# Six stages of a graph network in one block, each stage's first graphs started in the last steps of the one before

## The chip, the cores and the metric

The kernel runs on one core of a Trainium2 chip. The metric is the device time of one execution in microseconds, the median of three runs; lower is better. A profiled execution of the same program gives the rows that are read here.

## What is computed

There are 64 graphs of 128 nodes with 384 features, in fp32. Four modules follow one another, and two of them have two layers, so that six stages each read all 64 graphs from DRAM and write all 64 back. Cut to what matters:

```
h = resnorm(x  + digcn(x,  adj, L0))       # stage 1
h = resnorm(h  + attention(h, adj, L1))    # stage 2: 12 heads, adj added to the scores
r = h
h = exp_gnn(h, adj, L2[0])                 # stage 3
h = resnorm(r + exp_gnn(h, adj, L2[1]))    # stage 4
r = h
h = digcn(h, adj, L3[0])                   # stage 5
out = resnorm(r + digcn(h, adj, L3[1]))    # stage 6

digcn: a = softmax(h hT / sqrt(384)) * adj; a = a / sum(a)
       ctx = upper(a) (h WlT + bl) + diag(a) (h WsT + bs) + lower(a) (h WrT + br)
       relu(layernorm(ctx) * gamma + beta)
exp_gnn: u = masked sum of left and right bilinear forms of h; e = exp(u) * adjT
       ctx = eT (h WT + b) / row sums; relu(layernorm(ctx) * a + b)
```

## The kernel before

A stage is a function (`digcn`, `exp_gnn`, `attention`) that allocates its tiles, opens a block of its own with one program for each engine, and closes it. The block's end is a meeting point of all engines: the next stage's first load, first wait and first matmul come after the last store of the stage has landed. So the six stages follow each other in time.

Inside a stage `steps` (L51) runs a body once per graph index c: some steps written out for the first graphs, a hardware loop of four graphs per round, then the last four graphs and the drain. A body holds operations of several graphs at once: in `digcn`, step c has the scores, the softmax and the three projections of graph c, the transposed weights and the context product of graph c-1, the normalisation of c-2, the residual and the second normalisation of c-3 and the store of c-4. Every engine works its program strictly in order, so the order in a body is the order of the work, and semaphores alone tie the engines together.

Products are made in fp32r from a high and a low half (`mm3`, L241 to L243: three matmuls for one). ACT copies the high half, POOL or DVE subtracts it from the whole. The weights are split in the same way: `load_weights` (L117) fetches the next stage's three or four matrices at the start of a stage, and `next_split` has ACT (L124) and POOL (L128) split one whole matrix (128 x 1152) in each of the steps 60, 61, 62 (and 63).

The bias of a projection enters as a matmul of a tile of ones with a 128 x 384 tile that holds the bias's high half in row 0, its low half in row 32, and zeros elsewhere (L342, L676, L1018): thirteen such tiles. `bias_hi` (L145) and `bias_lo` (L151) fill ten of them at the end of stage 1, one partition wide.

Names that the text uses: `z` (L473), mean and spread (L489, L503), `nmr` (L528) and `nmr2` (L542) are DVE's chain in `digcn` after the context product, with POOL's powers (L441, L450) between; `t` (L407) is ACT's normalised row and L456, L458 POOL's gain and shift of it; `o` (L416) the stage's result. In `attention`, `xTl` (L1146) is the low half of the transposed input, L1156 the scores with adj added, L1185 the last number that POOL's weighting of the 12 heads (L1110) waits for; `half_qk` makes the q or k half of two graphs in 27 matmuls and waits for `xTl` of both.

Of the kernel before, what the change touches and what calls it, by code (L numbers as in the profile page):

```python
# [3 lines left out]

# [44 lines left out]
def steps(eng, body, tail, head=1):  # L49

    for c in range(-head, 2 * U):  # L51
        body(0, c)
    with eng.Fori(U, LAST - U // 2 + 1, U // 2) as K:
        for c in range(U):
            body(K, c)
    for c in range(U + tail):
        body(LAST, c)


def program(nc, x_in, adj_in, w_in, bias_in, gain_in, out, scratch):  # L60
    ctx = ExitStack()
    with ctx:
        core = Core(nc, ctx, x_in, adj_in, w_in, bias_in, gain_in)

        digcn(core, 0, x_in, x_in, scratch[0], bias=0, gain=0, closing=True)
        attention(core, 1, scratch[0], scratch[1])
        exp_gnn(core, 2, scratch[1], None, scratch[2], gain=2, bias=5)
        exp_gnn(core, 3, scratch[2], scratch[1], scratch[3], gain=4, bias=6)
        digcn(core, 4, scratch[3], None, scratch[4], bias=7, gain=6, closing=False)
        digcn(core, 5, scratch[4], scratch[3], out, bias=10, gain=8, closing=True)  # L70
# [3 lines left out]
WEIGHTS = [(0, 3), (3, 4), (7, 3), (10, 3), (13, 3), (16, 3)]  # L74


class Core:


    def __init__(self, nc, ctx, x_in, adj_in, w_in, bias_in, gain_in):  # L80
        self.nc, self.ctx, self.sems, self.phases_with = nc, ctx, {}, {}
        self.adj_in, self.w_in, self.bias_in, self.gain_in = adj_in, w_in, bias_in, gain_in
        self.ident = self.sb("ident", [128, 128])
        self.upper = self.sb("upper", [128, 128])
        self.lower = self.sb("lower", [128, 128])
        self.lowtri = self.sb("lowtri", [128, 128])
        self.ones = self.sb("ones", [128, 128], fp32r)
        self.scalars = self.sb("scalars", [128, len(SCALARS)])
        self.bias = self.sb("bias", [128, NB, D], fp32r)
        self.gain = self.sb("gain", [128, NG, D])  # L90
        self.w_raw = self.sb("w_raw", [128, 4, KT, D])
        self.w_hi = self.sb("w_hi", [128, 2, 4, KT, D], fp32r)
        self.w_lo = self.sb("w_lo", [128, 2, 4, KT, D], fp32r)
# [12 lines left out]

    def load_weights(self, sp, n):
        first, count = WEIGHTS[n]  # L110
        for m in range(count):
            if n:

                before = [p for p in range(n) if m < WEIGHTS[p][1]]
                if before:
                    sp.wait_ge(self.sem(f"w_lo{m}"), len(before))
            sp.dma_start(self.w_raw[:, m], self.w_in[first + m]).then_inc(self.sem(f"w_loaded{m}"), 16)  # L117

    def uses(self, n, m):
        return sum(m < WEIGHTS[p][1] for p in range(n + 1))  # L120

    def split_hi(self, act, n, m):
        act.wait_ge(self.sem(f"w_loaded{m}"), 16 * self.uses(n, m))
        act.activation(self.w_hi[:, n % 2, m], self.w_raw[:, m], ACT.Copy).then_inc(self.sem(f"w_hi{m}"), 1)  # L124
# [14 lines left out]
FIRST, OTHERS = slice(0, 3), slice(3, NB)  # L139


def bias_hi(core, act, raw, rows):
    act.wait_ge(core.sem("bias_clear"), 1 if rows is FIRST else 2)
    for p in (0, LO_ROW):
        act.activation(core.bias[p:p + 1, rows], raw[p:p + 1, rows], ACT.Copy).then_inc(core.sem("bias_hi"), 1)  # L145


def bias_lo(core, dve, raw, rows):
    dve.wait_ge(core.sem("bias_hi"), 2 if rows is FIRST else 4)
    p = slice(LO_ROW, LO_ROW + 1)  # L150
# [3 lines left out]
def setup_sync(core, sp, raw):

    for p in (0, LO_ROW):
        sp.dma_start(raw[p:p + 1], core.bias_in.unsqueeze(0)).then_inc(core.sem("bias_loaded"), 16)
    core.load_weights(sp, 0)  # L160


def setup_gpsimd(core, pool):
# [14 lines left out]
    pool.memset(core.ones[:, :].bitcast(fp32), 1.0).then_inc(s("ones"), 1)  # L178


def setup_scalar(core, act, raw):

    act.wait_ge(core.sem("bias_loaded"), 2 * 16)
    bias_hi(core, act, raw, FIRST)
    for m in range(WEIGHTS[0][1]):
        core.split_hi(act, 0, m)


def setup_vector(core, dve, raw):
# [4 lines left out]
    for m in range(WEIGHTS[0][1]):  # L194
        core.split_lo(dve, 0, m)
# [1033 lines left out]
```

## Time and profile before

| | |
|---|---|
| runs, median (lowest to highest) | 3140.44 us (3139.67 to 3143.48) |
| profiled execution, its own time | 3142.52 us |
| its span, first to last instruction | 3140.8 us |
| mean granted TensorE clock | 0.969 |
| busy: PE, DVE, ACT, POOL | 93%, 78%, 53%, 73% |
| matmuls | 21504 |
| DMA queue of the kernel | 248.48 MB, 32.6% of 16 engines |

The span is cut by stage. A stage's steady part is read from how often one line of it repeats, and the joints between stages from PE's idle time, the granted clock and what the other engines still do there. TensorE's clock is granted at one of two levels, 2.4 GHz (1.0 in the rows) and 1.2 GHz (0.5).

### The profile page before, as it was taken

The numbers are of one execution on the slowest core, as the hardware profiler recorded it, in microseconds if no ns is written. First come the engines' busy times: TensorE is split into PE (matmuls) and PEld (weight loads), VectorE is DVE, ScalarE is ACT, GpSimd is POOL, SyncE is SP. The second block draws the span as 40 slices with busy tenths as digits, with TensorE's granted clock in tenths as the row PEclk, the third lists the DMA queues.
The fourth block names the chain that finished last, engine by engine and source line by source line (L and its number), as shares of the span: only waits on it lengthen the run. The fifth ranks groups of instructions, "written<-read, shape, count | busy, mean of one in ns | idle before, by whom it ended". The sixth has DMA issues, their size and how long they took to land. (4 is left out here: it accounts for less than half of the span.)

```text
span 3140.8 us, 77925 instructions
## 1 busy us (share of the span) xinstructions
PE 2911.3 (93%) x21504; PEld 2831.6 (90%) x21504; DVE 2450.8 (78%) x7049; ACT 1675.1 (53%) x4632; POOL 2296.9 (73%) x3234
## 2 busy tenths in 40 slices
PE   8999995999999987999995998995999997999998
PEld 8999994999999976999985888985999997999998
DVE  7999994777777764666674777775788887899998
ACT  4555554878878872444442444443444444455554
POOL 5777784888888884777774888886566666677777
PEclk9999997999999998999997999998999999999999
DMA  5333332222222213333323444442322221433332
GB/s 159 95 93 93 93 76 70 64 63 67 63 62 67 63 45 79 80 79 79 76 57 89 101 94 95 97 94 57 88 65 64 64 65 50 89 93 93 93 92 74
DMA packets 745377, 249.60 MB, mean 79 GB/s; under 512 B 603458, under 2 KB 742722, under 8 KB 745154
## 3 DMA queue, kind: packets, MB, share of 16 engines
q1 hardware_dynamic: 745284, 248.48, 32.6%
q8 instruction: 44, 0.72, 0.1%
q14 instruction: 49, 0.40, 0.0%
HBM read 172.79 MB, written 75.50 MB: 79 GB/s over the span
## 5 line engine op out<-in xcount | busy, mean ns | idle before, releaser
L242 PE MATMUL bank<-w_lo,xTh 128*128 128x384 f32 x2304 | 778.2, 338 | 0.0
L243 PE MATMUL bank<-w_hi,xTl 128*128 128x384 f32 x2304 | 777.2, 337 | 0.0
L241 PE MATMUL bank<-w_hi,xTh 128*128 128x384 f32 x2304 | 776.6, 337 | 0.0
L241 PE MATMUL bank<-xTh,w_hi 128*128 128x256 f32 x1728 | 497.6, 288 | 44.3 <-POOL xTl L751 42.2
L243 PE MATMUL bank<-xTh,w_lo 128*128 128x256 f32 x1728 | 491.8, 285 | 0.0
L242 PE MATMUL bank<-xTl,w_hi 128*128 128x256 f32 x1728 | 491.7, 285 | 0.0
L241 PEld LDWEIGHTS bank<-w_hi,xTh 128*128 128x128 f32 x2304 | 437.1, 190 | 0.0
L242 PEld LDWEIGHTS bank<-w_lo,xTh 128*128 128x128 f32 x2304 | 436.1, 189 | 0.0
L243 PEld LDWEIGHTS bank<-w_hi,xTl 128*128 128x128 f32 x2304 | 436.1, 189 | 0.0
L241 PEld LDWEIGHTS bank<-xTh,w_hi 128*128 128x128 f32 x1728 | 334.5, 194 | 45.9 <-issue 43.4
L407 ACT ACTIVATE t<-z,sm 128x384 f32<-128x384 f32 x192 | 136.3, 710 | 426.2 <-DVE sm L528 426.2
L1067 ACT ACTIVATE e<-a,hs 128x128 f32<-128x128 f32 x768 | 297.9, 392 | 114.0 <-DVE hs L1160 114.0
L434 POOL TENSOR_TENSOR eTl<-eT,eTh 128x256 fp32r<-128x256 f32 x192 | 178.8, 931 | 239.9 <-ACT eTh L396 239.9
L242 PEld LDWEIGHTS bank<-xTl,w_hi 128*128 128x128 f32 x1728 | 334.5, 194 | 0.0
L243 PEld LDWEIGHTS bank<-xTh,w_lo 128*128 128x128 f32 x1728 | 334.1, 193 | 0.0
L456 POOL TENSOR_TENSOR t<-t,gain 128x384 f32<-128x384 f32 x192 | 198.1, 1032 | 67.9 <-ACT t L407 60.3
L444 POOL TENSOR_TENSOR xTl<-xT,xTh 128x384 fp32r<-128x384 f32 x192 | 194.4, 1013 | 34.7 <-ACT xTh L400 34.7
L342 PE MATMUL bank<-bias,ones 128*128 128x384 f32 x576 | 211.9, 368 | 1.0 <-DVE hLl L532 0.8
L771 POOL TENSOR_TENSOR t<-t,gain 128x384 f32<-128x384 f32 x128 | 129.9, 1015 | 105.4 <-ACT t L726 105.4
L1110 POOL TENSOR_TENSOR e<-e,hs 128x384 f32<-128x384 f32 x256 | 204.0, 828 | 2.3 <-DVE hs L1185 2.3
L353 PE MATMUL bank<-xT 128*128 128x128 f32 x1152 | 161.7, 277 | 47.3 <-DVE xT L552 47.3
L458 POOL TENSOR_TENSOR t<-t,gain 128x384 f32<-128x384 f32 x192 | 193.7, 1009 | 15.1
(161 smaller groups left out, 8174.3 us busy)
## 6 DMA issues: line engine op xcount, KB each, us to landing
x<-scratch SPq DMA_DIRECT2D x1024, 48.0 KB, 2.3
scratch<-o SPq DMA_DIRECT2D x192, 192.0 KB, 2.3
res<-scratch SPq DMA_DIRECT2D x192, 192.0 KB, 2.4
adj<-adj SPq DMA_DIRECT2D x384, 64.0 KB, 2.0
scratch<-y SPq DMA_DIRECT2D x128, 192.0 KB, 1.9
x<-x SPq DMA_DIRECT2D x256, 48.0 KB, 2.3
res<-x SPq DMA_DIRECT2D x64, 192.0 KB, 2.4
x<-scratch SPq DMA_DIRECT2D x64, 192.0 KB, 3.1
```

Of the source, the lines that this page charges most:

```text
L241: pe.matmul(out, lhs[0], rhs[0], start=first, stop=False)
L242: pe.matmul(out, lhs[0], rhs[1], start=False, stop=False)
L243: return pe.matmul(out, lhs[1], rhs[0], start=False, stop=last)
L342: pe.matmul(bank[:, 0:D], core.ones[:, :], core.bias[:, bias + m], start=True, stop=False)
L353: last = pe.matmul(bS[:, 0:N], xT32[:, c % 2, kt], xT32[:, c % 2, kt], start=kt == 0, stop=kt == KT - 1)
L407: act.activation(t[:, (c - 2) % 2], z[:, (c - 2) % 2], ACT.Identity, bias=col(c - 2, NMR), scale=col(c - 2, RSTD)).then_inc(S("t"), 1)
L434: pool.tensor_tensor(eTs[1][:, :, :], eT[:, :, :], eTs[0][:, :, :].bitcast(fp32), ALU.subtract).then_inc(S("eT_lo"), 1)
L444: pool.tensor_tensor(xT[1][:, (c + 1) % 2], xT32[:, (c + 1) % 2], xT[0][:, (c + 1) % 2].bitcast(fp32), ALU.subtract).then_inc(S("xT_lo"), 1)
L456: pool.tensor_tensor(tt, tt, core.gain[:, gain], ALU.mult).then_inc(S("gained"), 1)
L458: pool.tensor_tensor(tt, tt, core.gain[:, gain + 1], ALU.add).then_inc(S("shifted"), 1)
L1067: last = act.activation(e[:, c % 2, i], a[:, i], ACT.Exp, bias=hs[:, c % 2, NM, i:i + 1], accum_out=hs[:, c % 2, ES, i:i + 1])
L1110: pool.tensor_tensor(ee, ee, m[:, RK, part].unsqueeze(2).to_broadcast([128, KT, N]), ALU.mult)\
```

## The change

All six stages run in one block. A stage is now three things: its tiles, a set of waits towards the stage before it, and for each engine a function that issues one step; PE's is cut in three parts. `run` strings them together: in the last eight steps of a stage (60 to 67, of which 64 to 67 are its drain) each engine issues the old stage's step and then the new stage's step c - 4, that is the new stage's run-up -4 to -1 beside the old graphs 60 to 63, and the new graphs 0 to 3 beside the drain. On PE the old and the new step alternate by parts. Twelve graphs instead of eight are written out ahead of the loop.

- The rings `x`, `res`, `adj`, `y`, `o` are shared by all stages; a new stage's first use of a slot waits for the old stage's last use of it (`slot_free`, `y_free`, `o_free`). A load of a graph that the stage before wrote waits for that graph's store (`in_dram`); that of graph 8 waits for the last two stores.
- The thirteen bias tiles become one 128 x 384 tile with all high rows and all low rows, and a bias product takes one column of `pick` (ones at the two rows of its bias), read as a 128 x 128 tile with step 0. The work that filled ten tiles at the end of stage 1 is gone.
- The weights of the next stage are loaded in step 4 and split in pieces of 128 x 384, two a step, in steps 6 to 10 (or 11); `w_raw` shares its place with `w_lo`.
- PSUM banks are dealt out anew so that neighbouring stages share fewer; gains are loaded in two parts.

The diff, cut to its core:

```diff
-def steps(eng, body, tail, head=1):
-
-    for c in range(-head, 2 * U):
-        body(0, c)
-    with eng.Fori(U, LAST - U // 2 + 1, U // 2) as K:
-        for c in range(U):
-            body(K, c)
-    for c in range(U + tail):
-        body(LAST, c)
+def run(eng, bodies):
+
+
+    for c in range(-HEAD_STEPS, U):
+        for part in bodies[0]:
+            part(eng, 0, c)
+    for body, following in zip(bodies, bodies[1:] + [None]):
+        for c in range(U, PROLOGUE):
+            for part in body:
+                part(eng, 0, c)
+        with eng.Fori(PROLOGUE // 2, LAST - U // 2 + 1, U // 2) as K:
+            for c in range(U):
+                for part in body:
+                    part(eng, K, c)
+        for c in range(2 * U):
+            for i, part in enumerate(body):
+                part(eng, LAST, c)
+                if following:
+                    following[i](eng, 0, c - HEAD_STEPS)
...
+    def bias_product(self, pe, out, m):
+
+        pe.matmul(out, self.pick[:, m:m + 1].to_broadcast([128, 128]), self.bias[:, :], start=True, stop=False)
...
     def next_split(self, eng, split, n, K, c):
 
-        if isinstance(K, int) and K == LAST and n + 1 < len(WEIGHTS) and 0 <= c < WEIGHTS[n + 1][1]:
-            split(eng, n + 1, c)
...
+        if isinstance(K, int) and K == 0 and n + 1 < len(WEIGHTS):
+            for piece in (2 * (c - 6), 2 * (c - 6) + 1):
+                if 0 <= piece < KT * WEIGHTS[n + 1][1]:
+                    split(eng, n + 1, piece // KT, piece % KT)
...
+    def slot_free(self, ring, K, c, slots=U):
+
+
+        if isinstance(K, int) and 2 * K + c < slots and self.prev and self.prev.kind != self.kind:
+            name, per = RINGS[self.prev.kind][ring]
+            return self.prev.sem(name), self.prev.upto(name, LAST, c, per=per)
+        name, per = RINGS[self.kind][ring]
+        return self.sem(name), self.upto(name, K, c - slots, per=per)
+
+    def in_dram(self, sp, K, c):
+
+        if self.prev and isinstance(K, int) and K == 0:
+            if c < 8:
+                sp.wait_ge(self.prev.sem(f"stored{c % 2}"), self.prev.moved("stored", 0, c, 2, 16))
+            elif c == 8:
+                for i in range(2):
+                    sp.wait_ge(self.prev.sem(f"stored{i}"), self.prev.moved("stored", LAST, U - 2 + i, 2, 16))
```

DVE's order where stage 1 ends and stage 2 begins. Before, stage 1's last steps end, the block closes, and stage 2's run-up and first scores follow:

```order
L528 SCALAR_TENSOR_TENSOR sm<-sm 128x1
L542 SCALAR_TENSOR_TENSOR sm<-sm 128x1
L151 TENSOR_TENSOR bias<-bias_raw,bias 1x3840
L497 SCALAR_TENSOR_TENSOR y<-t,res 128x384
L513 BN_STATS sm<-y 128x6
L522 BN_AGGR sm<-sm 128x2
L542 SCALAR_TENSOR_TENSOR sm<-sm 128x1
L300 UNCONDITIONAL_BRANCH
L1137 UNCONDITIONAL_BRANCH
L1146 TENSOR_TENSOR xTl<-bank,xTh 128x3x128 x4
L1156 SCALAR_TENSOR_TENSOR a<-bank,adj 128x384
```

In the change, step 64 on DVE (`_first` are stage 1's tiles, `_attn` stage 2's; L587 is `z`, L643 and L657 are `nmr` and `nmr2`, L1270 is the low half of x, L1280 the first scores of stage 2):

```order
L1270 TENSOR_TENSOR xTl_attn<-bank,xTh_attn 128x3x128
L587 SCALAR_TENSOR_TENSOR z_first<-bank,sm_first,selfp_first 128x384
L599 TENSOR_TENSOR eT_first<-bank,lower 128x128
L600 TENSOR_TENSOR eT_first<-bank,upper 128x128
L603 BN_STATS sm_first<-z_first 128x6
L612 SCALAR_TENSOR_TENSOR y<-t_first,res 128x384
L618 BN_AGGR sm_first<-sm_first 128x2
L628 BN_STATS sm_first<-y 128x6
L637 BN_AGGR sm_first<-sm_first 128x2
L643 SCALAR_TENSOR_TENSOR sm_first<-sm_first 128x1
L657 SCALAR_TENSOR_TENSOR sm_first<-sm_first 128x1
L1270 TENSOR_TENSOR xTl_attn<-bank,xTh_attn 128x3x128
```

The low half of stage 2's graph 3, which had nothing of stage 1 ahead of it, now stands behind ten operations of stage 1's drain.

POOL's order in step 65 and the start of 66 of the change (L578, L580 are gain and shift of stage 1, L1236 the weighting of the 12 heads of stage 2's first graph, L1254 its sums of scores):

```order
L561 TENSOR_TENSOR sm_first<-sm_first,scalars 128x1
L563 TENSOR_TENSOR sm_first<-sm_first,scalars 128x1
L570 TENSOR_TENSOR sm_first<-sm_first,scalars 128x1
L572 TENSOR_TENSOR sm_first<-sm_first,scalars 128x1
L578 TENSOR_TENSOR t_first<-t_first,gain 128x384
L580 TENSOR_TENSOR t_first<-t_first,gain 128x384
L1236 TENSOR_TENSOR e_attn<-e_attn,hs_attn 128x384 x4
L1254 TENSOR_TENSOR half_attn<-a_attn 128x768
```

Before, the weighting stood first in its step, behind the sums of scores of the graph before alone; now stage 1's powers, gain and shift of graph 63 come ahead of it.

POOL's order in one of the steps 6 to 11 of stage 1 in the change, where the weights of stage 2 are split:

```order
L203 TENSOR_TENSOR w_lo<-w_raw,w_hi 128x384 x2
L556 TENSOR_TENSOR eTl_first<-eT_first,eTh_first 128x256
L561 TENSOR_TENSOR sm_first<-sm_first,scalars 128x1
L563 TENSOR_TENSOR sm_first<-sm_first,scalars 128x1
L566 TENSOR_TENSOR xTl_first<-xT_first,xTh_first 128x384
```

Before, one `w_lo<-w_raw,w_hi 128x1152` stood in that place, in the steps 60 to 63.

## Rows read from the trace of the kernel before

**Rows 1.** Windows of ten steps in stages 1 to 5, in order.
```profile
core 0: us, PE busy (x) PEld busy (x) DVE busy (x) ACT busy (x) POOL busy (x), PEclk, DMA share, GB/s
100.00:170.50 70.50, 70.50 (x432) 70.50 (x431) 66.32 (x213) 38.45 (x90) 54.76 (x81) 1.00 0.39 94
800.00:902.40 102.40, 102.40 (x1093) 94.72 (x1092) 79.63 (x181) 82.37 (x322) 83.73 (x101) 1.00 0.22 64
1400.00:1468.30 68.30, 67.02 (x492) 65.42 (x492) 45.91 (x145) 28.18 (x66) 52.06 (x81) 1.00 0.37 79
1900.00:1974.00 74.00, 65.56 (x481) 63.97 (x480) 58.33 (x172) 33.41 (x72) 60.01 (x98) 1.00 0.43 97
2300.00:2370.50 70.50, 70.50 (x432) 70.50 (x431) 60.30 (x181) 33.31 (x81) 45.27 (x61) 1.00 0.29 65
```
**Rows 2.** Lines that PE issues once per graph; nanoseconds, then first and last start, us.
```profile
L1018 PE MATMUL bank<-bias,ones x59: 338/338/338, 534.8 to 1128.7; 128*128 128x384 f32 x59
L676 PE MATMUL bank<-bias,ones x61: 333/337/443, 1219.5 to 1631.1; 128*128 128x384 f32 x61
L676 PE MATMUL bank<-bias,ones x59: 335/337/525, 1707.2 to 2140.3; 128*128 128x384 f32 x59
L359 PE MATMUL bank<-ident,delta x63: 272/273/273, 2680.1 to 3117.4; 128*128 128x128 f32 x63
```
**Rows 3.** Timeline of PE: first matmuls of stages 1, 2, 6, and the last; start, duration.
```profile
12.70 0.55 PE L353 MATMUL bank<-xT 128*128 128x128 f32 x1 [12.70 <-DVE xT L552]
...
503.40 0.88 PE L1042 MATMUL bank<-ident,x 128*128 128x128 f32 x3 [26.91 <-DMA x<-scratch]
...
2670.46 0.77 PE L353 MATMUL bank<-xT 128*128 128x128 f32 x2 [14.82 <-DVE xT L552]
...
3128.30 0.52 PE L243 MATMUL bank<-hRh,eTl 128*128 128x384 f32 x1
```
**Rows 4.** Window of the first joint, from PE's last matmul of stage 1.
```profile
476.49:523.40 46.91, 16.45 (x123) 15.10 (x123) 14.84 (x25) 16.23 (x33) 9.78 (x11) 0.62 0.27 91
```
**Rows 5.** Timeline of ACT at the end of stage 1.
```profile
476.55 6.81 ACT L145 ACTIVATE bias<-bias_raw 1x3840 fp32r<-1x3840 f32 x2
```
**Rows 6.** Timeline of DVE: a drain step of stage 1, and stage 2's first graph.
```profile
471.50 0.61 DVE L473 SCALAR_TENSOR_TENSOR z<-bank,sm,selfp 128x384 f32<-128x384 f32 x1
...
475.74 0.16 DVE L542 SCALAR_TENSOR_TENSOR sm<-sm 128x1 f32<-128x1 f32 x1 [0.62 <-POOL sm L450]
...
518.06 0.56 DVE L1146 TENSOR_TENSOR xTl<-bank,xTh 128x384 fp32r<-128x384 f32 x1 [3.43 <-ACT xTh L1081]
...
526.20 0.17 DVE L1185 SCALAR_TENSOR_TENSOR hs<-hs 128x12 f32<-128x12 f32 x1
```
**Rows 7.** The page's costliest groups: stage 1's normalised row and its gain.
```profile
L407 ACT ACTIVATE t<-z,sm 128x384 f32<-128x384 f32 x192 | 136.3, 710 | 426.2 <-DVE sm L528 426.2
...
L456 POOL TENSOR_TENSOR t<-t,gain 128x384 f32<-128x384 f32 x192 | 198.1, 1032 | 67.9 <-ACT t L407 60.3
```
**Rows 8.** Timeline of POOL: weighting of the heads of stage 2's first graph.
```profile
526.45 3.19 POOL L1110 TENSOR_TENSOR e<-e,hs 128x384 f32<-128x384 f32 x4 [1.08 <-DVE hs L1185]
```
**Rows 9.** Window of the end of stage 2, from the last but one scores.
```profile
1157.47:1189.10 31.63, 23.09 (x216) 19.31 (x212) 17.45 (x41) 16.96 (x63) 25.61 (x31) 0.89 0.12 39
```
**Rows 10.** The page's costliest groups: a 128 x 384 subtraction on POOL.
```profile
L444 POOL TENSOR_TENSOR xTl<-xT,xTh 128x384 fp32r<-128x384 f32 x192 | 194.4, 1013 | 34.7 <-ACT xTh L400 34.7
```
**Rows 11.** Timelines of PE, POOL and DVE in a step of stage 1 with a split.
```profile
452.39 0.83 PE L353 MATMUL bank<-xT 128*128 128x128 f32 x6
...
461.21 0.83 PE L353 MATMUL bank<-xT 128*128 128x128 f32 x6
...
456.32 2.69 POOL L128 TENSOR_TENSOR w_lo<-w_raw,w_hi 128x1152 fp32r<-128x1152 f32 x1 [0.38 <-ACT w_hi L124]
...
457.00 2.42 DVE L497 SCALAR_TENSOR_TENSOR y<-t,res 128x384 f32<-128x384 f32 x1
```
**Rows 12.** Lines by shape, 2750 to 2950 us: weight load of a bias product.
```profile
L342 PEld LDWEIGHTS bank<-bias,ones 128*128 128x128 f32 x86 | 16.2, 188 | 0.0
```

More of the change, by code:

```diff
@@ L63, in program @@
         core = Core(nc, ctx, x_in, adj_in, w_in, bias_in, gain_in)
[L65 to L70, printed above, removed]
+        here, bank = core.arena, core.banks
@@ new lines, in program @@
+        first = digcn_tiles(here.beside(), "first")
+        exps = exp_tiles(here, "exp")
+        attn = attention_tiles(here.beside(), "attn")
+        last = digcn_tiles(here.beside(), "last")
+        core.bias_raw = here.beside().tile("bias_raw", [128, D])
+        d0 = digcn(core, None, 0, first, x_in, x_in, scratch[0], bias=0, gain=0, closing=True,
+                   banks=(bank[7], bank[1], bank[3], bank[2], bank[5], bank[4]))
+        a1 = attention(core, d0, 1, attn, scratch[0], scratch[1])
@@ new lines, in program @@
+        e2 = exp_gnn(core, a1, 2, exps, scratch[1], None, scratch[2], gain=2, bias=5)
+        e3 = exp_gnn(core, e2, 3, exps, scratch[2], scratch[1], scratch[3], gain=4, bias=6)
+        late = (bank[0], bank[3], bank[1], bank[2], bank[5], bank[6])
+        d4 = digcn(core, e3, 4, last, scratch[3], None, scratch[4], bias=7, gain=0, closing=False, banks=late)
+        d5 = digcn(core, d4, 5, last, scratch[4], scratch[3], out, bias=10, gain=2, closing=True, banks=late)
+        stages = [s.programs for s in (d0, a1, e2, e3, d4, d5)]
@@ L87, in __init__ @@
[L87 to L93, printed above, removed]
+        self.arena = Arena(nc, -(-nc.sbuf_base // 32) * 32, nc.sbuf_usable_end)
+        sb = self.arena.tile
@@ L111, in load_weights @@
         for m in range(count):
[L112 to L124, printed above, removed]
@@ L156, in setup_sync, with split_hi @@
[L156 to L159 removed]
+            sp.dma_start(self.w_raw[:, self.slot(n, m)], self.w_in[first + m])\
+                .then_inc(self.sem(f"w_loaded{m}"), 16)
+    def split_hi(self, act, n, m, kt):
+        i = self.slot(n, m)
+        act.wait_ge(self.sem(f"w_loaded{m}"), 16 * sum(m < w[1] for w in WEIGHTS[:n + 1]))
+        act.activation(self.w_hi[:, i, kt], self.w_raw[:, i, kt], ACT.Copy).then_inc(self.sem("w_hi"), 1)
@@ new lines, in scores @@
+    def scores(pe, K, c):
+        pe.wait_ge(S("qk"), T("qk", K, c + 1, per=2))
+        pe.wait_ge(S("a_parts"), T("a_parts", K, c - 1, per=R))
+        for ct in range(KT):
+            for r in range(R):
+                rows = slice(r * HEAD, (r + 1) * HEAD)
+                last = pe.matmul(banks[r][:, ct * N:(ct + 1) * N], qk[rows, c // 2 % 2, ct, c % 2],
+                                 qk[rows, c // 2 % 2, KT + ct, c % 2], start=True, stop=True)
+        last.then_inc(S("scores"), 1)
@@ new lines, in transpose_x, with first @@
+    def transpose_x(pe, K, c):
+        pe.wait_ge(S(f"loaded{c % U}"), B("loaded", K, c, U, 16))
+        pe.wait_ge(S("eT_parts"), T("eT_parts", K, c - 5, per=KT))
+        pe.wait_ge(S("xT_lo"), T("xT_lo", K, c - 1))
+        for kt in range(KT):
+            last = pe.transpose(bT[:, kt * N:(kt + 1) * N], x[:, c % U, kt * 128:(kt + 1) * 128], core.ident[:, :])
+        last.then_inc(S("xT_ps"), 1)
+    def first(pe, K, c):
+        if isinstance(K, int) and K == 0 and c == -2:
+            core.weights_ready(pe, n)
+        if ph.follows("d", K, c):
+            pe.wait_ge(*prev.every("hL_lo"))
+            pe.wait_ge(*prev.every("hR_lo"))
+            pe.wait_ge(*prev.every("eT"))
+        if ph.follows("d", K, c, at=1):
+            pe.wait_ge(*prev.every("z"))
+        if is_live(K, c):
+            scores(pe, K, c)
```

1737 lines of the change are left out of this document (889 added, 848 removed).

## The prediction

> **What bounds the kernel now.** I read the windows of steady steps first. In stages 1, 2 and 5 PE is busy for the whole window at a clock of 1.00, in stage 3 for 67.0 of 68.3 us; only stage 4 leaves it idle, 65.6 of 74.0 [rows 1]. So the steady part is PE's, and nothing that DVE, ACT or POOL do there costs time unless it reaches PE. Next I read how often a line that PE issues once per graph comes back: stage 6 (437.3 / 62) 7.05 us a graph, stage 2 (593.9 / 58) 10.24, stage 3 (411.6 / 60) 6.86, stage 4 (433.1 / 58) 7.47 [rows 2]. Stages 1 and 5 do stage 6's products. 64 graphs at these rates are 3 x 451.4 + 655.4 + 439.0 + 477.9 = 2926.5 us.
>
> The span is 3140.8 us, so 214.3 us are not steady work. PE starts at 12.7 and ends at 3128.8, which leaves 12.7 ahead and 12.0 behind it; stage 6 takes 3128.8 - 2670.5 = 458.3 from its first to its last matmul, 7.0 more than 64 graphs [rows 3]. These 31.7 us have no neighbour stage. The other 182.6 belong to the five joints, 36.5 each. Third, the timeline there: PE waits 26.9 us at the first joint, for a load that may only be issued when the block has closed, and 14.8 at the last [rows 3]. The rest of a joint is drain, run-up and clock: in the 46.9 us after stage 1's last matmul PE is busy for 16.5 at a granted clock of 0.62, so much of stage 2's run-up went at 1.2 GHz after the idle time [rows 4].
>
> **The change part by part.** The profiled time is 3142.52 us, 1.7 over its span and 2.1 over the median of the runs; the sum is made against the span, then moved by 1.7 and -2.1.
>
> *Removed.* With the blocks gone, PE has graphs 0 to 3 of the new stage beside the drain. Of each operation of a step either the old or the new stage has one, so a joint holds no more work than steady steps do. If every engine kept up, all 182.6 us would go, among them the 6.8 us in which ACT splits bias rows while `t` and `o` of the last graphs wait behind it [rows 5].
>
> *Joint 1 to 2, put back: 18 us.* The engines do the whole old step and then the new one, and this makes waits. (a) In steps 61 and 62 PE's transposes and the first q half need the low half of x, DVE's last operation of the step; DVE is busy for 66.3 of 70.5 us in stage 1 [rows 1], so it has no lead. I take 3 us. (b) In step 64 the second q half needs the low half of graph 3, behind ten operations of the drain. That chain, `z` to `nmr2`, takes 475.9 - 471.5 = 4.4 us today [rows 6], because DVE waits in it for POOL. With the subtraction and the first scores on DVE, 0.6 each [rows 6], PE is held to 5.6 us into the step; its own work ahead of that, the first scores behind their waits, fills 1.3. Cost 4.3. (c) In step 65 `z` of graph 63 stands behind DVE's whole block for stage 2's first graph, 526.4 - 518.1 = 8.3 us [rows 6], so it starts 12.7 us after step 64 did. POOL's weighting of the heads stands behind that graph's gain and shift: `z` to `nmr` 3.5, `t` 0.7, gain and shift 2.0 [rows 7], the first quarter of the weighting 0.8 [rows 8]: 19.7 us. PE's own work in step 64 after its wait I put at 6.6 us (a step of 10.2 without the output product, the transposes of weights and the weighted values, which have no graph yet), so it ends at 12.2; it waits some 2.3 for ACT's copies, has the scores of graph 1 done by 15.5, and then waits 4.2 for the weighting. Queued behind PE's wait are the next k half and the values, which ACT waits for. 2.3 + 4.2, and 2.7 until the order has settled: 9.2. (d) Waits of this length can lower the clock; I take 1.5.
>
> *Joint 2 to 3: 12 us.* From the last but one scores to PE's last matmul are 31.6 us today, with PE busy for 23.1 [rows 9]. Its 8.5 us of waiting are stage 2's own chain of softmax, weighting and output product. The order puts the new stage's products behind the transposes that wait in it, so they fill little of the 8.5; the clock there, 0.89 [rows 9], costs another 0.11 x 31.6 = 3.5.
>
> *Joints 3 to 4, 4 to 5, 5 to 6: 5, 7 and 6 us.* Old and new stage share a shape, or the new one is `digcn`, whose 30 projection matmuls of graph 0 cover the first drain of 4.4 us on DVE. The second shows: graph 0's weights, transposed and split, come after two chains on DVE and after gain and shift on POOL, 2.0 [rows 7]. I take one drain and 1 to 3 us of followers.
>
> Joints together: 48 us. Bounds: 15 (3 each, if what is put off hides beside PE's queue) and 88 (the 4.4 us of drain shown in each of four steps at five joints).
>
> *Weight splits: 13 us.* They move from the last steps to steps 6 to 11 and cost POOL two pieces of 1.01 us a step [rows 10] instead of one of 2.69 [rows 11]. POOL's busy time a step with them: stage 1 5.48 + 2.03 = 7.51 against 7.05, for 6 steps 2.8 us; stage 2 10.40 against 10.24, stage 3 7.24 against 6.86, stage 4 8.03 against 7.47, for 4.5 steps each 0.7, 1.7 and 2.5; stage 5 6.56, nothing [rows 1]. That is 7.7. The method gives today's split step 5.48 + 2.69 = 8.17, but one took 461.21 - 452.39 = 8.82 [rows 11], so I add 5 for order. Bounds 3 and 28 (the 1.8 us over a steady step that this one took, for each of 16 matrices). DVE's operation beside that split, `y`, took 2.42 us [rows 11] and ended with it. The Trainium skill, "SBUF — State Buffer", section "Who interferes with whom", has the reason: a DVE instruction with two inputs in SBUF is locked out for the whole of a POOL instruction that reads SBUF. The trace agrees (2.42 us beside 2.69). By that rule every one of the 24 split steps would hold DVE for up to one piece, 24 us instead of 13, and the time would be 3030.
>
> *At no cost.* Start: the bias work shrinks but the third matrix still lands last, 0 (-1 to 1). Bias products: as many as before, same columns. SP issues what it issued, old stores ahead of new loads; a load comes two to three steps ahead of its use, which hides the wait for a store. If that lead is gone, see the third rival. Loop rounds: one less per stage; steps are 7.05 in and out of loops, so 0.
>
> Sum: 2926.5 + 31.7 + 48 + 13 = 3019.2 of span; 3020.9 as profiled; **3019 us** as a median. That is 121 us less.
>
> **The rivals.**
> *The joints dissolve.* For it: each engine's work in a joint is that of steady steps, and PE is never more than a step ahead. Against: DVE's 66.3 of 70.5 us in stage 1 [rows 1] and stage 2's own chain. 2926.5 + 31.7 + 15 + 8 gives 2981.
> *The joints chain.* Old then new on every engine, each merged step shows the drain: 88 us and splits of 28. For it: 8.3 us of DVE's block between two drains. Against: the projections of graph 0 need little of it. 2926.5 + 31.7 + 88 + 28 gives 3074.
> *The loads come late.* SP is one queue; a store that waits for `o` holds the new stage's loads behind it, and PE keeps a wait like today's smallest, 14.8 [rows 3], at each joint: 74 us more, 3093. Against it: the rings are four deep. This is the case in which the change does not do what it says.
> *The broadcast column is slow to load: slower than before.* There are 768 bias products (three in each of three stages, one in each of three others, 64 graphs). Their weight load takes 188 ns now [rows 12]. With an operand of step 0 no row shows the price. If it were read at a quarter of the rate, 0.56 us more, PE would pay 430 us and the time would be 3449; it is slower than before from 128 / 768 = 0.17 us on. The Trainium skill, "TensorE: Matmul & The Clock Gate", section "LDWEIGHTS (loading the stationary operand)", says a load's time goes by its number of columns alone, which would make this zero; no run here shows it. From below, a gain is excluded: the load is hidden beside the matmul before it.
>
> **How the numbers follow.** The forecast, with joints of 30 to 75 us, gets 0.55; dissolved joints 0.17, chained ones 0.17, late loads 0.06, the slow column 0.04, and 0.01 for a tie by several of these. The likeliest gives 3019. The range runs from the dissolved joints with cheap splits (2926.5 + 31.7 + 15 + 3 = 2976, less a little for the start) to the chained ones with a margin: 2972 to 3088. Outside lie the slow column and most of the late loads. About 0.2% can be told from no change, some 6 us. All cases but the slow column and the tie are faster: 0.95, 0.01, 0.04.
>
> **What would show it.** In the profile after, PE has no wait over some 6 us between 13 us and the end; the granted clock's mean rises from 0.969 towards 0.99; graphs come every 7.05, 10.24, 6.86 and 7.47 us as before. The first joint has the longest waits, on DVE's low half of x in step 64 and POOL's weighting in step 65. Steps 6 to 11 of stages 1 to 4 are up to 1 us longer, those of stage 5 not. Wrong would be: a steady step that is longer (bias products), a wait for a load at a joint, or a joint 1 to 2 that costs no more than the last one.

## The result and the profile after

The changed kernel takes **3018.07 us** (median of 4 runs, 3017.17 to 3018.49) against 3141.01 (3139.67 to 3143.48) on the same chip: a ratio of 0.9607, 95% interval 0.9591 to 0.9624. The forecast was 3019, the range 2972 to 3088. The profiled execution took 3017.91 us, 1.8 more than its span.

From the page of the changed kernel, the span, the busy time, the granted clock in slices, and the shares of the chain that ended last:

```profile
span 3016.1 us, 75904 instructions
...
PE 2891.2 (96%) x21504; PEld 2810.0 (93%) x21504; DVE 2420.2 (80%) x7053; ACT 1664.3 (55%) x4667; POOL 2303.6 (76%) x3265
...
PEclk9999999999999999999999999999999999999999
...
PE 47%; DVE 19%; POOL 16%; issue 11%; ACT 5%; DVEq 1%; DMA 0%; ACTq 0%; POOLq 0%; SPq 0%
```

PE does the same 21504 matmuls and the mean clock is 0.992 (0.969 before). The chain can now be followed through the whole kernel: its shares add up to 99% of the span (14% before). Windows of ten steady steps in stages 1, 2, 3 and 4, as in [rows 1]:

```profile
100.00:170.90 70.90, 70.44 (x426) 70.02 (x426) 66.37 (x211) 38.23 (x90) 54.80 (x81) 1.00 0.38 91
700.00:801.40 101.40, 101.40 (x1091) 93.71 (x1091) 78.55 (x180) 82.41 (x322) 83.85 (x101) 1.00 0.22 65
1350.00:1418.50 68.50, 66.92 (x492) 65.36 (x490) 45.84 (x146) 28.22 (x65) 52.03 (x81) 1.00 0.36 77
1800.00:1873.20 73.20, 67.50 (x493) 65.80 (x492) 57.55 (x176) 35.28 (x75) 61.90 (x101) 1.00 0.43 99
```

Lines that PE issues once per graph, in the steady part of stages 1, 2 and 4 (nanoseconds, then first and last start), as in [rows 2]:

```profile
L488 PE MATMUL bank<-ident,delta_first x41: 272/273/273, 152.1 to 435.6; 128*128 128x128 f32 x41
...
L173 PE MATMUL bank<-bias,pick x45: 337/337/337, 648.8 to 1094.9; 128*128 128x384 f32 x45
...
L173 PE MATMUL bank<-bias,pick x41: 335/337/346, 1744.7 to 2037.4; 128*128 128x384 f32 x41
```

That is 283.5 / 40 = 7.09 us a graph in stage 1 (7.05 before), 446.1 / 44 = 10.14 in stage 2 (10.24) and 292.7 / 40 = 7.32 in stage 4. The 7.47 of the prediction for stage 4 before is a mean that starts at graph 2; the first three rounds of four graphs go faster there, at 6.8 to 7.3 us a graph. From graph 24 to graph 52 the same line of the kernel before gives

```profile
L676 PE MATMUL bank<-bias,ones x29: 335/337/525, 1869.2 to 2079.9; 128*128 128x384 f32 x29
```

210.7 / 28 = 7.53. Over these graphs stages 3, 5 and 6 stay within 0.02 of what they were.

With such lines the whole span can be cut in the same way for every kernel. A steady step is the mean from graph 24 to graph 52; the splits are the time from graph 4 to graph 24 beyond twenty steady steps; a joint is the time from graph 52 of a stage to graph 4 of the next beyond steady steps. Us:

| | before | change | forecast |
|---|---|---|---|
| 384 graphs at the steady steps | 2928.7 | 2912.1 | 2926.5 |
| start, end, stage 6's own | 31.0 | 31.9 | 31.7 |
| five joints | 183.2 | 47.7 | 48 |
| weight splits, steps 4 to 24 | -2.1 (the splits lie in the joints) | 24.5 | 13 |
| span | 3140.8 | 3016.1 | 3019.2 |

So the sum of the joints came out as worked out. Two terms did not, the steady steps by -14 and the splits by +11.5 us, and they nearly cancel.

The first joint. PE's waits from 440 to 530 us (line that waited, releaser: us in total, times, longest):

```profile
PE bank L1107 <- POOL e_attn L1236: 5.9, 1, 5.9
PE bank L375 <- DVE a_attn L1280: 4.6, 1, 4.6
PE bank L375 <- DVE xTl_attn L1270: 2.2, 1, 2.2
PE bank L1160 <- DVE xTl_attn L1270: 1.3, 1, 1.3
PE bank L1083 <- issue: 0.8, 1, 0.8
PE bank L1083 <- DVE z_first L587: 0.4, 1, 0.4
PE bank L1160 <- DMA x<-scratch: 0.3, 1, 0.3
PE bank L375 <- DVE oTl_attn L1266: 0.3, 1, 0.3
```

The four longest are waits that the prediction named; the 26.9 us for a load [rows 3] are gone. DVE in step 64 makes `z` first and the second low half of x ten operations later:

```profile
482.55 0.62 DVE L587 SCALAR_TENSOR_TENSOR z_first<-bank,sm_first,selfp_first 128x384 f32<-128x384 f32 x1 [2.68 <-PE bank L377]
...
486.81 0.16 DVE L657 SCALAR_TENSOR_TENSOR sm_first<-sm_first 128x1 f32<-128x1 f32 x1 [0.63 <-POOL sm_first L572]
488.11 0.56 DVE L1270 TENSOR_TENSOR xTl_attn<-bank,xTh_attn 128x384 fp32r<-128x384 f32 x1 [1.15 <-ACT xTh_attn L1210]
488.59 0.55 DVE L1280 SCALAR_TENSOR_TENSOR a_attn<-bank,adj 128x384 f32<-128x384 f32 x1
```

POOL in step 65 has the weighting of the heads behind powers, gain and shift of graph 63, while PE waits for it from 498.9 to 504.8:

```profile
499.25 0.19 POOL L561 TENSOR_TENSOR sm_first<-sm_first,scalars 128x1 f32<-128x1 f32 x1 [3.94 <-DVE sm_first L618]
...
502.16 1.00 POOL L580 TENSOR_TENSOR t_first<-t_first,gain 128x384 f32<-128x384 f32 x1
503.11 3.19 POOL L1236 TENSOR_TENSOR e_attn<-e_attn,hs_attn 128x384 f32<-128x384 f32 x4
```

In both long waits the clock fell to half, to 1.2 GHz, and stayed there for 6.8 us (windows: length, then PE busy, PEld, DVE, ACT, POOL, clock):

```profile
486.30:493.10 6.80, 3.82 (x18) 3.85 (x19) 4.79 (x10) 5.04 (x20) 3.19 (x4) 0.50 0.34 96
503.30:510.20 6.90, 5.42 (x26) 5.35 (x27) 4.34 (x9) 5.95 (x26) 5.82 (x6) 0.51 0.24 66
```

PE worked for 3.8 + 5.4 = 9.2 us in them. Half of that, 4.6 us, is my estimate of the price of the clock.

### The profile page after: what moved, and what is told of

It is laid out like the page before. It is cut to its first block, busy times and chain, and to the rows that moved or that the text cites. A ratio compares the mean times of both kernels' runs of the same rounds, so it can differ in the third digit from the quotient of the medians.

```text
span 3016.1 us, 75904 instructions
## 1 busy us (share of the span) xinstructions
PE 2891.2 (96%) x21504; PEld 2810.0 (93%) x21504; DVE 2420.2 (80%) x7053; ACT 1664.3 (55%) x4667; POOL 2303.6 (76%) x3265
## 4 chain that ended last, share of the span: by engine, by line
PE 47%; DVE 19%; POOL 16%; issue 11%; ACT 5%; DVEq 1%; DMA 0%; ACTq 0%; POOLq 0%; SPq 0%
PE bank L375 12%; PE bank L376 12%; PE bank L377 12%; POOL xTl_exp L871 3%; PE bank L479 3%; PE bank L173 2%; PE bank L1107 2%; POOL sm_exp L881 2%; POOL t_exp L891 2%; PE bank L1083 1%; PE bank L1149 1%; POOL eTl_exp L875 1%; ACT t_exp L848 1%; DVE sm_first L643 1%; POOL mask_exp L868 1%
## 5 line engine op out<-in xcount | busy, mean ns | idle before, releaser
L376 PE MATMUL bank<-w_lo,xTh_last 128*128 128x384 f32 x1152 | 389.2, 338 | 0.0
L375 PE MATMUL bank<-w_hi,xTh_last 128*128 128x384 f32 x1152 | 387.6, 336 | 0.0
L377 PE MATMUL bank<-w_hi,xTl_last 128*128 128x384 f32 x1152 | 385.7, 335 | 0.0
L1196 ACT ACTIVATE e_attn<-a_attn,hs_attn 128x128 f32<-128x128 f32 x768 | 298.0, 393 | 112.1 <-DVE hs_attn L1284 112.1
L375 PE MATMUL bank<-xTh_exp,w_hi 128*128 128x256 f32 x1152 | 326.5, 283 | 0.2 <-issue 0.2
L376 PE MATMUL bank<-xTl_exp,w_hi 128*128 128x256 f32 x1152 | 326.1, 283 | 0.0
L377 PE MATMUL bank<-xTh_exp,w_lo 128*128 128x256 f32 x1152 | 326.0, 283 | 0.0
L173 PE MATMUL bank<-bias,pick 128*128 128x384 f32 x768 | 277.6, 361 | 3.9 <-ACT eT_attn L1217 1.1
L377 PEld LDWEIGHTS bank<-xTh_exp,w_lo 128*128 128x128 f32 x1152 | 221.2, 192 | 0.0
L376 PEld LDWEIGHTS bank<-xTl_exp,w_hi 128*128 128x128 f32 x1152 | 221.1, 192 | 0.0
L1236 POOL TENSOR_TENSOR e_attn<-e_attn,hs_attn 128x384 f32<-128x384 f32 x256 | 204.2, 830 | 0.0
```

What stands on the lines that cost most here:

```text
L173: pe.matmul(out, self.pick[:, m:m + 1].to_broadcast([128, 128]), self.bias[:, :], start=True, stop=False)
L375: pe.matmul(out, lhs[0], rhs[0], start=first, stop=False)
L376: pe.matmul(out, lhs[0], rhs[1], start=False, stop=False)
L377: return pe.matmul(out, lhs[1], rhs[0], start=False, stop=last)
L1196: last = act.activation(e[:, c % 2, i], a[:, i], ACT.Exp, bias=hs[:, c % 2, NM, i:i + 1], accum_out=hs[:, c % 2, ES, i:i + 1])
L1236: pool.tensor_tensor(ee, ee, m[:, RK, part].unsqueeze(2).to_broadcast([128, KT, N]), ALU.mult)\
```

## The experiments

Five questions: what the overlap itself is worth, whether the first joint is a matter of order, what the splits cost and on which engine, whether their place matters, and why the steady steps changed.

**1. No overlap.** In the first run every engine issues the whole drain and then the run-up; in the second SP alone issues the first loads of the new stage earlier.

```diff
         for c in range(2 * U):
-            for i, part in enumerate(body):
+            for part in body:
                 part(eng, LAST, c)
-                if following:
-                    following[i](eng, 0, c - HEAD_STEPS)
+        for c in range(2 * U):
+            for part in following or ():
+                part(eng, 0, c - HEAD_STEPS)
```

> The overlap is undone and nothing else: at each joint every engine, SP too, issues the whole drain of the old stage and then the run-up of the new one; one block, shared rings, weight pieces and bias rows stay. Theory A, the steps side by side are what gained: the five joints of the change cost 46 us beyond steady work in its trace; those of the kernel before cost 182.6 with some 28 of weight splits in them, so some 150, of which closing and opening a block is a small part. Near 3113 us (3090 to 3130). Rival B, the meeting point of the block was the cost, and without it engines run ahead of each other by themselves: 3018 + at most 40, so 3060 or less.

> As the run without overlap, but SP alone issues the loads of the new stage's first four graphs beside the old graphs 60 to 63. Theory A: late loads are a part of a joint, some 8 us of each (26.9 at the first and 14.8 at the last was the wait of PE today, with drain in it), so 40 us less than without: 3073 (3050 to 3095); the rest, drain and run-up one after the other, stays. Rival B: the loads were the joint; then below 3035.

Measured: 3098.31 us (3097.28 to 3100.43) and 3061.48 (3060.81 to 3063.09). Theory A holds in both. PE's longest wait at the first joint is for a load in the first run, and in the second for work of ACT and DVE that starts late:

```profile
PE bank L1158 <- DMA x<-scratch: 13.4, 1, 13.4
```

```profile
PE bank L1160 <- DVE xTl_attn L1270: 11.2, 1, 11.2
```

The cut by stage adds up the parts of the change (joints and splits together, since the splits lay in the joints before): 181.1 us before, 155.7 without overlap, 117.1 with early loads, 72.2 with all. The block's end with its meeting point, the bias work and the moved splits were together worth 25 us (no run sets them apart), the early loads 39, the other engines side by side 45. No one of them is the change.

**2. The order at the first joint.** The attention body is cut in two; its first operations stand ahead of the old stage's step on ACT, DVE and POOL, and in a second run on POOL alone.

```diff
-    ph.programs = Programs(sync, (scores_and_turned, projections, context), scalar, gpsimd, vector)
+    ph.programs = Programs(sync, (scores_and_turned, projections, context),
+                           (nothing, scalar), (nothing, gpsimd), (nothing, vector))
...
-    ph.programs = Programs(sync, (first, middle, closing), scalar, gpsimd, vector)
+    ph.programs = Programs(sync, (first, middle, closing),
+                           (scalar_first, scalar), (gpsimd_first, gpsimd), (vector_first, vector))
```

> The change, but the attention body on ACT, DVE and POOL is cut in two, and at the first joint its first operations (copies of v, the output and x; low halves of output and x; weighting of the heads) stand ahead of the old stage's step instead of behind it. Theory A, terms (a), (b) and the weighting of (c) are order: of PE's waits of 1.29, 2.22, 4.56 and 5.88 us at this joint most go, and with them part of 14 us at half clock: 9 to 16 us less, 3002 to 3009. Rival B, the wait only moves (graph 63's context then waits for what was put behind): 0 to 3 us less.

> As the run before, but on POOL alone: the weighting of stage 2's heads stands ahead of stage 1's powers, gain and shift in steps 65 to 67. Theory A: the wait of 5.88 us before the transposes of the weights goes or shrinks to 1, 4 to 7 us less, 3011 to 3014; the wait of 4.56 for the low half of x stays. Rival B: 0 to 2 us less.

Measured: 3011.28 us (3010.51 to 3011.81), 6.8 less than the change and short of the 9 to 16; and 3022.14 (3021.08 to 3025.04), 4 more, which neither theory had. PE's longest waits from 440 to 530 us with three engines turned:

```profile
PE bank L379 <- DVE a_attn L1292: 4.4, 2, 3.0
PE bank L1089 <- issue: 2.1, 1, 2.1
PE bank L379 <- DVE y L616: 1.8, 1, 1.8
PE bank L1089 <- DVE z_first L591: 1.7, 1, 1.7
```

and with POOL alone:

```profile
PE bank L379 <- DVE oTl_attn L1274: 5.8, 1, 5.8
PE bank L379 <- DVE a_attn L1288: 4.6, 1, 4.6
PE bank L1113 <- ACT v_attn L1210: 3.4, 1, 3.4
```

With all three turned, the waits for x (1.3 and 2.2) and for the weighting (5.9) are gone. The wait for the first scores on DVE (4.6) is not: it is 4.4 in two waits, since these operations still stand behind the drain. And part of what now stands behind (`z`, `y`) is waited for instead. POOL alone only moves the wait: PE gets the weighting earlier and then waits for ACT's copy of v and DVE's low half of the output, which still stand behind old operations, and those behind POOL's powers, which are now later. So order is the cause of the waits for x and for the weighting. Turning it on POOL alone did not pay; ACT alone and DVE alone were not tried.

**3. What the splits cost, and where.** First all pieces of stages 2 to 5 are left out, with their loads; then POOL's pieces alone, with a second piece on ACT in their place.

```diff
-        if isinstance(K, int) and K == 0 and n + 1 < len(WEIGHTS):
+        if isinstance(K, int) and K == 0 and n == 0:
```

```diff
+            act.activation(self.w_lo[:, i, kt], self.w_raw[:, i, kt], ACT.Copy, scale=2.0 ** -13).then_inc(self.sem("w_lo"), 1)
...
-        core.next_split(pool, core.split_lo, n, K, c)
```

> Stages 3 to 6 use the weights of stages 1 and 2 again: left out are the loads of weights and all pieces of ACT and POOL in stages 2 to 5; the products are as many and as large, of other weights. The run without POOL's pieces had ACT's twice and fell by 7 us only, so ACT may pay too. Theory A, the pieces of both engines are all that the split steps of stages 2 to 5 cost: 4.9, 9.0, 7.2 and 1.1 us go, 2996 (2993 to 2999). Rival B, part of it is the first twenty steps themselves (order not yet settled after the joint): up to 12 us stay, 3000 to 3008.

> POOL makes no low halves of weights in steps 6 to 11; left out is the subtraction: ACT writes a scaled copy of the weights in their place (0.5 us a piece more on ACT), so that the products are those of other weights, in the same number and shape. Theory A, POOL is what the pieces hold up: the 24 us that the split steps cost beyond steady ones in the trace go, but for 1 to 5 us for ACT's second piece: 2994 to 3000. Rival B, the pieces cost on ACT or by their loads: 3013 to 3025.

Measured: 2997.77 us (2996.40 to 3000.52), theory A; and 3011.05 (3009.82 to 3011.71), as neither said. By stage, 1 to 5, the splits cost 2.3, 4.9, 9.0, 7.2 and 1.1 us in the change; without any in stages 2 to 5 the excess of those stages is -0.6, 0.9, -1.1 and 0.0. With ACT's pieces doubled and POOL's gone it is 0.3, 7.1, 3.6, 6.0 and 0.0: stage 3 was paying for POOL, stage 2, where ACT is busy for 82.41 of 101.40 us, pays for ACT as well, and in stage 4 this run doesn't tell the two apart. The first run leaves out loads and pieces together. Runs of the next experiment that keep the loads bound what these can cost: 0.7 us in stage 2 and 2.8 in stage 3.

**4. Their place.** One piece a step for twice as many steps; then the same with the pieces where POOL pauses in its step; then, in stage 3, behind a wait for `nq` (with the turned order of the second experiment, and stage 4's pieces back at the start of the step).

```diff
-            for piece in (2 * (c - 6), 2 * (c - 6) + 1):
-                if 0 <= piece < KT * WEIGHTS[n + 1][1]:
-                    split(eng, n + 1, piece // KT, piece % KT)
+            piece = c - 6
+            if 0 <= piece < KT * WEIGHTS[n + 1][1]:
+                split(eng, n + 1, piece // KT, piece % KT)
...
+            if not closing and isinstance(K, int) and K == 0 and c >= 6:
+                pool.wait_ge(S("nq"), T("nq", K, c - 2))
+                core.next_split(pool, core.split_lo, n, K, c)
             pool.wait_ge(S("t"), T("t", K, c - 2))
```

> One piece a step in steps 6 to 17 (14) instead of two in steps 6 to 11 (10), at the same place, the start of POOL's step; twenty steps written out. My prediction's method, busy time alone: POOL's 5.20 + 1.01 in stage 3, 6.19 + 1.01 in stage 4 and 8.38 + 1.01 in stage 2 all fit, the pieces cost nothing: 2994 to 2998. Theory A, POOL's waits for answers to its own results are no slack (stage 3: 5.20 + 1.44 of waiting for t + 1.01 = 7.65 against 6.85, 9 steps, 7 us; stage 4: 6.19 + 0.8 + 1.01 against 7.32, 6 us; stage 2: 8.38 + 1.6 + 1.01 against 10.14, 3 to 8 us): 16 to 21 us of the 24 stay, 3010 to 3015. By the rule that POOL locks DVE out for each piece the cost goes by the number of pieces, which is the same: 3018.

> As the run before, but in stages 2 to 4 the piece stands where POOL waits in its step: in stages 3 and 4 behind the first two powers, where it waits 1.44 and 0.6 us for t and the second mean, in stage 2 behind the quarter sums, where it waits 0.83. Theory A: what is left over is 0 in stage 3, 0.3 to 0.5 for 9 steps in stage 4 and 0.2 in stage 2: 4 to 7 us of the 24 stay, 2997 to 3002, some 13 less than at the start of the step. Lock rule: no difference between the two. Busy time alone: no difference either, both at 2994 to 2998.

> Two edits together, read apart by stage. First joint as in the run where ACT, DVE and POOL were turned: 5 us less there. Weight pieces one a step: stage 2 behind the quarter sums, stage 4 at the step's start as in the run with one piece a step, and in stage 3 behind a wait for the number nq, so that DVE's small operations with two inputs in SBUF are done when POOL starts the piece. Theory A, the piece in POOL's pause held DVE's den, 0.89 us instead of 0.16, and that was its cost (0.75 us a step, 6.7 in stage 3): now 0 to 2.5 us in stage 3, in all 24.5 - 9.5 = 15 and 6.8 less, 2996 (2993 to 2999). Rival B, the cost is POOL's own time in whatever place: stage 3 stays at 6 to 8 us and the time at 3000 to 3003.

Measured: 3010.56 us (3009.36 to 3011.30), 3010.81 (3008.61 to 3012.60) and **2997.33** (2996.96 to 2998.75). The splits cost 16.9 us at the start of the step (0, 2.3, 7.8, 6.8, 0), as theory A said: busy time alone would have it near zero. In the pauses they cost 17.4 (0, 0.7, 6.7, 9.9, 0), against every expectation. For stage 3 a step of it shows why; why stage 4 pays 9.9 in its pause and 6.8 at the start of the step stays open. First the change, POOL's timeline:

```profile
1208.00 1.02 POOL L891 TENSOR_TENSOR t_exp<-t_exp,gain 128x384 f32<-128x384 f32 x1 [1.44 <-ACT t_exp L848]
...
1210.07 2.10 POOL L203 TENSOR_TENSOR w_lo<-w_raw,w_hi 128x384 fp32r<-128x384 f32 x2
...
1214.66 0.55 POOL L881 TENSOR_TENSOR sm_exp<-sm_exp,scalars 128x1 f32<-128x1 f32 x1
1216.65 1.02 POOL L891 TENSOR_TENSOR t_exp<-t_exp,gain 128x384 f32<-128x384 f32 x1 [1.44 <-ACT t_exp L848]
```

In each step POOL waits 1.44 us for an answer to its own power (L881, then DVE's `den` and `nq`, ACT's `t`), and pieces at the start of the step leave this wait as it is. Its step is 5.20 of work + 1.44, against 6.85 that a steady step takes, so there is room for 0.2 us and not for a piece. That DVE's operations beside the pieces are held is not the cost here, for DVE then waits for POOL's power:

```profile
1215.31 0.16 DVE L965 SCALAR_TENSOR_TENSOR sm_exp<-sm_exp 128x1 f32<-128x1 f32 x1 [2.98 <-POOL sm_exp L881]
```

Now with the piece in that pause, POOL and DVE:

```profile
1219.31 0.55 POOL L880 TENSOR_TENSOR sm_exp<-sm_exp,scalars 128x1 f32<-128x1 f32 x1
1219.83 1.01 POOL L203 TENSOR_TENSOR w_lo<-w_raw,w_hi 128x384 fp32r<-128x384 f32 x1
1222.04 1.02 POOL L891 TENSOR_TENSOR t_exp<-t_exp,gain 128x384 f32<-128x384 f32 x1 [1.19 <-ACT t_exp L848]
```

```profile
1219.97 0.89 DVE L965 SCALAR_TENSOR_TENSOR sm_exp<-sm_exp 128x1 f32<-128x1 f32 x1 [2.17 <-POOL sm_exp L880]
```

and behind the wait for `nq`:

```profile
1207.20 1.02 POOL L207 TENSOR_TENSOR w_lo<-w_raw,w_hi 128x384 fp32r<-128x384 f32 x1 [0.73 <-DVE sm_exp L982]
1208.18 1.01 POOL L900 TENSOR_TENSOR t_exp<-t_exp,gain 128x384 f32<-128x384 f32 x1
```

```profile
1206.58 0.16 DVE L974 SCALAR_TENSOR_TENSOR sm_exp<-sm_exp 128x1 f32<-128x1 f32 x1 [0.42 <-POOL sm_exp L887]
```

`den`, one number per partition, took 0.89 us beside the piece and ended with it; it takes 0.16 alone. So the pause was no free place: the answer that POOL waits for was held by POOL's own piece. Behind `nq` the piece lies beside ACT's `t`, and stage 3 pays 2.8 us and not 6.7; all splits cost 10.2, and the first joint is 5.0 us shorter as in experiment 2. This is the fastest version, 0.9541 of the kernel before (0.9525 to 0.9557).

**5. Why the steady steps changed.** Banks of stages 3 and 4 as before; banks of stage 1 as in stages 5 and 6 (without overlap, as in experiment 1); and, in the kernel before, `y` ahead of `ea` in the even steps of stage 4.

```diff
-    bG, bU, bH, bC = core.banks[0:3], (core.banks[3], core.banks[6]), core.banks[5], (core.banks[4], core.banks[7])
+    bG, bU, bH, bC = core.banks[0:3], core.banks[3:5], core.banks[5], core.banks[6:8]
```

```diff
-                   banks=(bank[7], bank[1], bank[3], bank[2], bank[5], bank[4]))
+                   banks=(bank[0], bank[3], bank[1], bank[2], bank[5], bank[6]))
```

```diff
                             g_lo(K, c, 0)
+                        if closing:
+                            residual(K, c)
                         masked(K, c)
```

> The change with the PSUM banks of stages 3 and 4 as they were before: scores in banks 3 and 4, contexts in 6 and 7, with the waits that the neighbours then need. Theory A, the deal of banks makes stage 4's steady step 7.32 instead of 7.47 us: 8 to 10 us more, 3026 to 3029, step 7.45 or more. Rival B, the phase of the loop's round (DVE's y beside POOL's xTl, 1.37 us before where it is 0.55 now, once a round of four) has another cause than the banks: step 7.32, time 3018 to 3021 (up to 3 for the waits at the joints).

> As the run without overlap, with stage 1 in the PSUM banks of stages 5 and 6. Theory A, the deal of banks is why stage 1's steady step is 7.09 us and theirs 7.05 with the same matmuls: the step falls to 7.05, the time by 2.4 us, 3096. Rival B, the place of its tiles in SBUF or its neighbours in time: the step stays 7.09.

> The kernel before, with one edit: in the even steps of stage 4 DVE makes y ahead of ea and not behind it. Today, once in a round of four graphs, y starts 80 ns behind POOL's xTl and takes 1.37 us; in the change it starts 20 ns ahead of it and takes 0.55. Theory A, who of the two comes first is what makes 7.47 or 7.32 us a graph: now y is ahead by half a microsecond, the step is 7.3 to 7.35 and the time 3130 to 3134. Rival B, the held y lies beside other waits: step 7.4 or more, within 3 us of the kernel before.

Measured: 3022.22 us (3021.59 to 3022.83) with stage 4 at 7.31, and 5.0 us more at joint 4 to 5 for the added waits; 3099.35 (3096.66 to 3101.43) with stage 1 still at 7.09; and 3154.88 (3152.67 to 3157.13), 13 us more than the kernel before (0.4%, ratio 1.0041, 1.0027 to 1.0055), with stage 4 at 216.1 / 28 = 7.72:

```profile
L676 PE MATMUL bank<-bias,ones x29: 335/338/525, 1875.0 to 2091.1; 128*128 128x384 f32 x29
```

The banks are no cause of either, and moving `y` did the reverse of what was expected. But its trace shows what was missed. DVE in an even step of stage 4 of the kernel before:

```profile
1929.43 0.28 DVE L785 TENSOR_TENSOR ea<-e,adjT 128x128 f32<-128x128 f32 x1
1929.63 1.37 DVE L822 SCALAR_TENSOR_TENSOR y<-t,res 128x384 f32<-128x384 f32 x1
```

with POOL's `xTl` from 1929.56 to 1930.58; of the change:

```profile
1857.02 0.28 DVE L900 TENSOR_TENSOR ea_exp<-e_exp,adjT_exp 128x128 f32<-128x128 f32 x1
1857.22 0.55 DVE L940 SCALAR_TENSOR_TENSOR y<-t_exp,res 128x384 f32<-128x384 f32 x1
```

with POOL's `xTl` from 1857.23 (1.42 long); and with `y` moved:

```profile
1936.65 0.55 DVE L792 SCALAR_TENSOR_TENSOR y<-t,res 128x384 f32<-128x384 f32 x1
1937.12 1.10 DVE L785 TENSOR_TENSOR ea<-e,adjT 128x128 f32<-128x128 f32 x1
```

with POOL's `xTl` from 1936.77. `y` is free there, but `ea` then stands beside POOL's operation and is held. In the odd steps the three kernels are alike: `ea` is held once a round of four graphs in each (0.94 us). Count the held operations in the two even steps of a round: none in the change at 7.32 us a graph, one (`y`) before at 7.53, two (`ea` in both) with `y` moved at 7.72. That fits 0.8 us of a round for each, and each takes 0.82 longer than it does alone. The clock is a rival: in the kernel before it fell to half five times between graphs 20 and 52, for 3.4 us each, and not once in the change. But there a round takes 30.0 to 30.2 us with a fall and 30.1 to 30.3 without. With `y` moved it fell in every round from graph 24 to graph 52, so its share in the second 0.8 is not known. No run takes the hold away from the kernel before. What put `y` 10 to 20 ns ahead of `xTl` in the change and 70 to 80 behind it before stays open, and so does stage 2's 0.10 us and stage 1's 0.04.

## Why the prediction was right, point by point

- *PE is the bound and the joints are what can go.* Right: of the 124.7 us by which the span is shorter, the joints gave 135.5 (183.2 to 47.7) and the steady steps 16.6; the splits, which left the joints for steps of their own, took back 26.6, start and end 0.9.
- *Joint 1 to 2, 18 us.* (a) 3 us for the low half of x: 1.3 + 2.2. (b) 4.3 for the second q half behind the drain: 4.6, by the operations named. (c) 9.2: the weighting was waited for 5.9 us (4.2 forecast), and where 2.3 for copies and 2.7 for settling were forecast, PE has two small waits, 0.8 and 0.4. (d) 1.5 for the clock: 4.6. Together 20 us, with the sizes of (c) and (d) off in opposite ways. Experiment 2 shows that (a) and the weighting of (c) are order; (b) was not taken away by it.
- *The other joints, 12, 5, 7 and 6 us.* The window of each joint, less its matmuls at the spacing of their steady steps, gives about 10, 7, 8 and 2. So the single joints are off by up to 4 us, both ways, and that their sum of 48 was met to 0.3 is in part luck; the bounds were 15 and 88.
- *Splits, 13 us: the step that failed.* 24.5 measured. "POOL's busy time a step with them" against the step left out that POOL waits in its own step for answers to its results: in stage 3 5.20 + 1.44 + 2.03 = 8.67 against 6.85, 1.82 for 4.5 steps, is 8.2 and not 1.7 (measured 9.0); in stage 4, where POOL's waits for DVE and ACT are 0.8 a step, 6.19 + 0.8 + 2.03 against 7.32 is 7.7 and not 2.5 (7.2). Other waits seem to give way: in stage 1 POOL waits 1.3 us a step for work that doesn't hang on its own results, and the prediction's way, 5.48 + 2.03 against 7.09, gives 2.5 (measured 2.3). In stage 5, 4.53 + 0.84 of waiting for `t` + 2.03 against 7.05 gives 1.6 (1.1). In stage 2 the prediction's way gives 1.2 against 4.9 measured: ACT's pieces, which it did not count, cost there too. Nor did `y` end with the old split [rows 11], as the prediction says, but 0.4 us behind it. The 24 us that the prediction works out from the lock are close to the sum, but not by that way: by it each of the 24 split steps pays alike, and the same pieces in twice the steps cost as much; the stages paid from 1.1 to 9.0 us and the spread pieces 16.9. The lock itself (the Trainium skill, "SBUF — State Buffer", section "Who interferes with whom") is seen in experiments 4 and 5: `den` took 0.89 us for 0.16, `y` 1.37 for 0.55. It prices the held operation; what the kernel pays depends on who waits for it.
- *Steady steps unchanged: failed too,* by -9.6 us in stage 4, -6.4 in stage 2, +2.2 in stage 1 and -0.6 in stage 3. The prediction took the durations of stage 4 as given, although a step of it held an operation of 1.37 us that takes 0.55 elsewhere. Its 7.47 was also 0.06 below the 7.53 at which stage 4 ran.
- *The rivals.* The joints neither dissolved nor chained. Late loads: PE's only wait for a load at any joint is 0.3 us, at the first. The broadcast column is as fast as the tile of ones was [rows 12], from 2750 to 2950 us by shape:

```profile
L173 PEld LDWEIGHTS bank<-bias,pick 128*128 128x128 f32 x84 | 15.8, 188 | 0.1
```

188 ns, as before. The Trainium skill, "TensorE: Matmul & The Clock Gate", section "LDWEIGHTS (loading the stationary operand)", lets a load's time go by its columns alone; the trace agrees, with 188 ns for 128 columns read with step 0 as for 128 that are stored. The price from which the change would have lost, 0.17 us in the prediction, is 121 / 768 = 0.16 by its own gain of 121 us.
- *The signs.* The longest wait of PE between its start and end is 5.9 us, the first joint's waits are on the operations named, and stage 5's split steps are longer by 1.1 us in all. "Up to 1 us longer" was too little for stage 3, where four split steps (from graph 6 to graph 10) took 34.4 us and four steady ones take 27.4.

The time was met to 1 us because errors of 14 us (steady steps) and 11.5 (splits) had opposite signs. The span was missed by 3.1 us, and what was added to it for the median, -0.4 where 2.0 was measured, made up for most of that. This closeness is luck. What the forecast earned is the sum of the joints, which makes the gain.

## What to carry to other kernels

When work is added to an engine, its room in a step is not the step less its busy time: add its pauses for answers to its own results, which here stayed as they were. When two programs are strung together on in-order engines, look for the waits that are left in the order within a step; where several engines make the chain, turning one alone can only move the wait, as it did here. And before a steady step is taken as given, look in it for an operation that takes longer than elsewhere.

## What was not expected of the hardware

- A DVE operation on one number per partition took 0.89 us beside a POOL operation on 128 x 384 and 0.16 without. So a small operation was held too.
- Two operations of DVE and POOL that start within 0.1 us of each other hold one another by who is first: `y` 1.37 and `xTl` 1.02 us, or `y` 0.55 and `xTl` 1.42. In a steady loop this repeats each round; the rates of the stage with and without it are 7.53 and 7.32 us a graph, 3% apart.
- A graph of stage 1 takes 7.09 us in the changed kernel, and one of stages 5 and 6 with the same matmuls 7.05. The banks aren't the reason; the place of the tiles was not tried.
